# Reading back the stacked query and key parts in one transfer of 72 rows in place of three of 24

**Profile.** The page is one execution under the profiler, slowest core; times in us unless marked ns, Lnnn a source line. Parts: engine busy times, 40 slices in busy tenths (PEclk is TensorE's granted clock), DMA queues, the critical chain, the costliest instruction groups (busy, mean ns, idle before and its releaser), DMA issues. The chain is left out here.

```text
span 512.7 us, 14201 instructions
## 1 busy us (share of the span) xinstructions
PE 437.2 (85%) x4597; PEld 330.8 (65%) x4597; DVE 338.2 (66%) x1121; ACT 298.9 (58%) x866; POOL 284.4 (55%) x428
## 2 busy tenths in 40 slices
PE   0576899999999999999999999999988820999993
PEld 0255676776776666776776666776756510999993
DVE  4436778686878778686878778686776332566662
ACT  0243566666766666666766666666645611777871
POOL 4255455646557574846557574846523331477774
PEclk9997999999999999999999999999999965899997
DMA  7615434234251524244252524234251323333330
GB/s 199 128 28 121 110 81 107 74 77 131 50 147 46 128 75 107 77 94 130 52 135 58 129 74 108 80 81 121 50 143 30 105 103 82 96 99 105 106 87 18
DMA packets 42604, 48.31 MB, mean 94 GB/s; under 512 B 8833, under 2 KB 35526, under 8 KB 42028
## 3 DMA queue, kind: packets, MB, share of 16 engines
q1 hardware_dynamic: 36828, 37.71, 29.4%
q0 software_dynamic: 2656, 6.31, 3.5%
q10 hardware_dynamic: 3056, 3.48, 3.1%
HBM read 31.73 MB, written 15.55 MB: 92 GB/s over the span
## 5 line engine op out<-in xcount | busy, mean ns | idle before, releaser
L864 DVE TENSOR_REDUCE nmax<-ps_max 128x2 f32<-128x512 f32 (+1 forms) x192 | 130.3, 686 | 76.6 <-PE ps_max L1128 75.0
L644 ACT ACTIVATE prob<-ps_exp 128x512 f32<-128x512 f32 x192 | 114.9, 600 | 60.3 <-PE ps_exp L1128 59.9
L1128 PE MATMUL ps_max<-kst,qst 128*128 128x128 bf16 (+1 forms) x768 | 76.2, 221 | 6.4 <-DMA kst<-k_parts 5.3
L1128 PE MATMUL ps_exp<-qst,kst 128*128 128x128 bf16 (+1 forms) x768 | 75.1, 219 | 0.2 <-DMA qst<-mT 0.2
L1128 PE MATMUL ps_pv<-prob,vals 128*32 128x128 f32 (+1 forms) x1024 | 67.9, 338 | 0.0
L1128 PEld LDWEIGHTS ps_max<-kst,qst 128*128 128x128 bf16 (+1 forms) x768 | 57.4, 100 | 13.7 <-DMA kst<-k_parts 6.2
L442 POOL TENSOR_TENSOR kh<-eqk,sk 128x256 f32<-128x256 f32 x16 | 9.8, 614 | 87.4 <-DVE sk L854 87.4
L1128 PEld LDWEIGHTS ps_exp<-qst,kst 128*128 128x128 bf16 (+1 forms) x768 | 55.0, 98 | 3.1 <-issue 0.4
L518 POOL DMA_INDIRECT by_expert<-rows,slot_u x32 | 33.7, 1052 | 29.0 <-DVE slot_u L940 24.0
L1128 PE MATMUL ps_max<-mask,ident 128*128 128x150 bf16 (+1 forms) x192 | 48.2, 251 | 0.0
L1128 PE MATMUL ps_exp<-mask,ident 128*128 128x150 bf16 (+1 forms) x192 | 48.2, 251 | 0.0
(11 more groups left out here) (176 smaller groups left out, 1039.8 us busy)
## 6 DMA issues: line engine op xcount, KB each, us to landing
qst<-q_parts SPq DMA_DIRECT2D x96, 96.0 KB
kst<-k_parts SPq DMA_DIRECT2D x96, 96.0 KB
tile_in<-by_expert SPq DMA_DIRECT2D x35, 128.5 KB, 2.1
q_parts<-part SPq DMA_DIRECT2D x16, 192.0 KB
k_parts<-part SPq DMA_DIRECT2D x16, 192.0 KB
x_in<-in_x SPq DMA_DIRECT2D x16, 128.0 KB, 2.3
q_parts<-part SPq DMA_DIRECT2D x16, 128.0 KB
prob<-in_w SPq DMA_DIRECT2D x2, 1024.0 KB, 4.8
```

Source lines behind the costliest of these rows:

```text
L644: act.activation(dst, src, ACT.Exp).then_inc(exp_ready, 1)
L864: dve.tensor_reduce(dst, src, axis=AX.X, op=ALU.max, negate=True).then_inc(max_read, 1)
L1128: return pe.matmul(o_, lhsT, rhs, start=start, stop=stop)
```

**Starting point.**

| what | before |
|---|---|
| median of three executions | 513.82 us |
| lowest, highest | 513.73, 517.06 us |
| the profiled execution: time, span | 514.44 us, 512.7 us |
| TensorE busy (matmul) | 437.2 us, 85% of the span |
| VectorE busy | 338.2 us, 66% |
| ScalarE busy | 298.9 us, 58% |
| GpSimd busy | 284.4 us, 55% |
| DMA, all queues | 48.31 MB, mean 94 GB/s |
| granted TensorE clock, mean | 0.964 of full speed |

**Task.**

```python
q = apply_rope(q)
k = apply_rope(k)
scores = jnp.einsum('bhqd,bhkd->bhqk', q, k) / np.sqrt(HEAD_DIM)
causal = jnp.tril(jnp.ones((t, t), dtype=bool))
scores = jnp.where(causal, scores, -jnp.inf)
attn = jax.nn.softmax(scores, axis=-1)
out = jnp.einsum('bhqk,bhkd->bhqd', attn, v).transpose(0, 2, 1, 3).reshape(b, t, D_MODEL)
```

**Modification.** For each half of the heads, the six transfers of 24 rows (three into `qst`, three into `kst`) become two of 72 rows. The source is written as a three-dimensional pattern: three groups, 24 rows in each, 2,048 bf16 elements in a row. Groups are one part apart for the queries, and zero apart for the keys. The bytes, their order on the queue (the three rows of zeros first), and their destinations are the same. The semaphore of a half now counts three transfers in place of seven.

```diff
                 cols = slice(g * HG * S, (g + 1) * HG * S)
                 sp.dma_start(qst[p][STACK:ROWS, cols].bitcast(u32), dram["no_max"]).then_inc(qk_spread[g], 16)
-                for a in range(PARTS):
-                    to = slice(PARTS * HD * a, PARTS * HD * (a + 1))
-                    sp.dma_start(qst[p][to, cols], dram["q_parts"][p, a:a + PARTS].rearrange("i (d n) -> (i d) n", d=HD)[:, cols]
-                                 ).then_inc(qk_spread[g], 16)
-                    sp.dma_start(kst[p][to, cols], dram["k_parts"][p].rearrange("i (d n) -> (i d) n", d=HD)[:, cols]
-                                 ).then_inc(qk_spread[g], 16)
+
+
+                for side, to, step_ in (("q_parts", qst, P * S), ("k_parts", kst, 0)):
+                    half = dram[side][p, 0:1, g * HG * S:(g + 1) * HG * S]
+                    groups = bass.AP(tensor=half.tensor, offset=half.offset,
+                                     ap=[[step_, PARTS], [H * S, PARTS * HD], [1, HG * S]])
+                    sp.dma_start(to[p][0:STACK, cols], groups).then_inc(qk_spread[g], 16)
...
-                    pe.wait_ge(qk_spread[g], (2 * PARTS + 1) * 16 * (b + 1))
+                    pe.wait_ge(qk_spread[g], 3 * 16 * (b + 1))
```

**Outcome.** Change in run time: +16.2%.

The changed kernel takes 599.04 us (median of six executions, 597.24 to 604.08), against 516.6 us for the kernel before in the same comparison. The ratio is 1.1623, with a 95% interval of 1.157 to 1.1677: slower by 16%. The forecast was 607 us, 540 to 675.

A forecast was written before the change was run, and what follows sets the result against it. The prediction took TensorE as the bound, at 23.1 us a step. With 5.6 us per transfer, each of 16 sequences is 5.8 us late, 93 us in all, so about 607 us, range 540 to 675 (slower 0.84).

The forecast's parts named there:

- The main cause: In the read-back, each 72-row transfer with outermost dimension 3 runs on three DMA engines, 24 rows or 98 KB on each.
- Where it lands: At the first half's read-back: 8 to 14.6 us for queries and keys, plus about 2 us latency, against 7.4 us available.
- The term for one transfer: One 72-row read-back transfer on three engines: 5.6 us taken, between about 4 us and 7.3 us at 13.4 GB/s per engine.
- the low bound: About 4 us for one 72-row transfer, estimated from the 1 MB load's 65.5 KB per engine in 4.8 us.
- not 5.8: Each of 16 sequences is 5.8 us late at the first half's read-back, within 2.6 to 9.2 us.
- the 2 us estimated: Latency of about 2 us, by estimate, on top of the first half's query and key transfers.
- the 93 forecast: Total delay over 16 sequences from the late first half: 93 us, within 42 to 147 us.
- The step that failed: Second half and maxima queue behind the first half on the same engines, mostly inside its delay; no size of their own.
- The saved issues: Four issues saved per half, 0.3 to 0.4 us each, mostly off the path: 1 to 3 us gain if nothing else changed.

**Why the prediction was right, and which of its terms were not.**

**The main cause, right: three DMA engines in place of twelve.** The prediction took from the busy share of the DMA engines (0.78 to 0.79 of 16) that a 24-row transfer runs on twelve of them, and expected a pattern whose outermost dimension is 3 to run on three. After the change the share is 0.19 during the read-back, three of 16. With the two source dimensions exchanged, so that 24 rows stand outermost and everything else stays, the kernel took 517.86 us, the same as before (ratio 1.0019, 0.9998 to 1.0039). With transfers half as large but the 3 still outermost it took 604.13 us, in one execution. So the pattern's outermost size makes the whole loss, and the size of a transfer makes none of it. The Trainium skill, "DMA: Bandwidth & Descriptors" (on why a DMA increments its semaphore by 16), states that the engines used are the largest number up to 16 that divides the outermost size of both patterns; the shares of 0.78 to 0.79 before, 0.19 after and up to 0.71 with the exchange agree.

**Where it lands, right.** The prediction put the cost at the first half of the heads, which has 7.4 us from issue to use. With only the second half in large transfers the kernel took 524.56 us, 1.8% over before; with only the first half, 617.56 us, and 585.3 us once the second half was also issued later, so that nothing ran beside the first. So the first half alone makes most of the loss, some 69 of 82 us.

**The term for one transfer, too large.** It put 5.6 us on a 72-row transfer, between 4 and 7.3, from the 13.4 GB/s that each of twelve engines had. Three engines alone move 78 to 80 GB/s, 26 GB/s each: 98.3 KB take 3.8 us, below even the low bound. From issue to use the first half takes 10.3 us in the step looked at, 2.9 us more than before, not 5.8; two transfers leave 2.7 us of the 10.3 for latency, somewhat more than the 2 us estimated. Over 16 sequences that is some 46 us (16 x 2.9), half of the 93 forecast.

**The step that failed: that the rest falls inside the same delay.** The prediction let the second half and the maxima queue behind the first half, mostly within its delay, and counted nothing for TensorE's clock. But TensorE waited 19.7 us for the maxima of the scores in all, beside the 56.8 us for the keys; where the second half stayed in transfers of 24 rows, this wait was at most 0.2 us. And after its stops TensorE ran at 0.50 of its clock for some microseconds: its 4597 matmuls were busy 464.6 us in place of 437.2, at a mean granted clock of 0.904 in place of 0.964. So of the 84.5 us by which the span grew (512.7 to 597.2), 27.4 are the same matmuls taking longer and 57.1 are idle time.

Both costs lie between the start of a first half and the next read-back, which stands behind the maxima of that sequence in the program order of one queue. In the step looked at, this part grew from 14.4 us (245.43 to 259.83 before) to 17.3 us (295.29 to 312.57 after), by 2.9 us. That part before and after (its length; busy us and instructions of TensorE's matmuls, its weight loads, VectorE, ScalarE, GpSimd; granted clock, DMA share, GB/s):

```profile
245.43:259.83 14.40, 13.44 (x153) 9.87 (x151) 10.90 (x38) 9.95 (x32) 10.28 (x14) 1.00 0.22 62
...
295.29:312.57 17.28, 15.72 (x151) 11.92 (x152) 9.75 (x30) 9.00 (x25) 9.99 (x15) 0.82 0.27 88
```

TensorE is busy 2.3 us longer for as many matmuls, at a granted clock of 0.82 in place of 1.00, and idle 0.6 us longer: the wait of 1.55 us for the maxima took the place of 0.96 us of other waits. So the clock is the larger of the two terms here. The end of that part before the change, in the timeline:

```profile
259.83 0.73 SPq L388 DMA_DIRECT2D qst<-mT  x1
```

So about half of that step's growth of 5.8 us is the late first half and half is what follows from it. The loop's mean is 28.0 us for a step in place of 23.1 (seven steps between the saves issued at 84.17 and 280.30). The first TensorE score also starts 5.1 us later (50.2 in place of 45.1), and from there to the last one 79.2 us more pass: 84.3 us, nearly the whole difference of the spans. The forecast total was near by luck: a transfer too dear and a delay not counted cancelled. These shares are read from the traces; what the maxima and the clock would each give back alone was not isolated, as with the second half's maxima issued on ScalarE's queue their wait stayed at 17.7 us and the time at 597.78 us.

**The saved issues, worth nothing.** The prediction held 1 to 3 us for them, if the spread stayed as wide. In the steps looked at, a transfer of 72 rows takes 0.68 to 0.76 us to issue in place of 0.29 to 0.40, so for a first half two cost 1.5 us and six 2.6 us, gaps included; and with the 24 rows outermost, where the spread is as wide as before, the time did not move (517.86 us).

**What to carry to other kernels.**

Before joining transfers, look at the outermost dimension of both patterns: the joined one should keep a size with a large divisor up to 16 there (24 gave about twelve engines here, 3 gave three), and a dimension of 3 belongs inside. When the rows are only summed over, as partitions in a matmul are, their order is free, and exchanging two dimensions on both operands is enough to do so. The busy share of the DMA engines while one kind of transfer is in flight, times 16, tells about how many engines it uses. And a late transfer costs more than its own delay: also what waits behind it in the same queue and on the same engines, and, here, the clock that TensorE lost after its stops.

**What the runs showed of the hardware that was not expected.**

A DMA engine's rate was lower where more of them worked on these rows. Three engines had 26 GB/s each; twelve, with the 24-row transfers, 13.4 GB/s each; about eleven (0.71 of 16), with the 72-row transfers and 24 rows outermost, 221 GB/s or 19 GB/s each. So four times the engines gave 2.1 to 2.8 times the bytes in a second. The rows that an engine has of one transfer differ too (24, 2 and 6), so the number of engines is not shown to be the only reason. Traffic issued later slowed what was already in flight: the first half in 72-row transfers took 12.6 us from issue to use beside the second half's 24-row transfers and 10.1 us without. Which shared part sets this was not tried.

A small transfer on ScalarE's queue was no faster than on SyncE's while large ones were in flight: the second half's maxima, 12 KB, took 6.0 us from issue to use on either.
